# A sequence block with attention and experts on one core: the places of the filler pieces between attention units

**Profiler page.** The page is one execution under the profiler, slowest core; times in us unless marked ns, Lnnn a source line. Parts: engine busy times, 40 slices in busy tenths (PEclk is TensorE's granted clock), DMA queues, the critical chain, the costliest instruction groups (busy, mean ns, idle before and its releaser), DMA issues. The chain is left out here.

```text
span 595.9 us, 11646 instructions
## 1 busy us (share of the span) xinstructions
PE 464.7 (78%) x3206; PEld 222.8 (37%) x3213; DVE 374.2 (63%) x1239; ACT 338.2 (57%) x464; POOL 184.4 (31%) x239
## 2 busy tenths in 40 slices
PE   4623786899989879998987998989995149999960
PEld 1412342344335324433533433433332126655540
DVE  7575474768766687865867785531153815767781
ACT  3200654758866676885775786769893224443430
POOL 3000431201363331335341226342115200344354
PEclk9766797989999999998999998779997559999995
DMA  3003121421031202113112102121003542232311
GB/s 115 18 0 104 62 64 64 147 82 51 27 101 60 90 29 79 51 39 112 59 53 70 54 27 80 70 74 36 1 1 104 197 127 56 77 95 80 89 54 35
DMA packets 28253, 40.73 MB, mean 68 GB/s; under 512 B 3176, under 2 KB 15656, under 8 KB 28208
## 3 DMA queue, kind: packets, MB, share of 16 engines
q1 hardware_dynamic: 24144, 32.03, 17.1%
q0 software_dynamic: 2816, 6.89, 3.5%
q10 hardware_dynamic: 1248, 1.29, 0.7%
HBM read 24.60 MB, written 15.57 MB: 67 GB/s over the span
## 5 line engine op out<-in xcount | busy, mean ns | idle before, releaser
L684 ACT ACTIVATE probs<-scores 128x1024 f32<-128x1024 f32 (+1 forms) x320 | 278.5, 941 | 109.5 <-PE scores L1219 108.1
L1238 PE MATMUL outputs<-probs,v_pad 128*32 128x512 f32 (+3 forms) x1536 | 165.3, 519 | 17.9 <-POOL probs L611 13.9
L1219 PE MATMUL scores<-qT,kT 64*128 64x512 f32 (+3 forms) x768 | 136.7, 417 | 26.6 <-ACT probs L684 15.2
L611 POOL TENSOR_SCALAR_AFFINE_SELECT probs<-probs 128x512 f32<-128x512 f32 x128 | 83.7, 667 | 236.7 <-ACT probs L684 236.5
L1219 PEld LDWEIGHTS scores<-qT,kT 64*128 64x128 f32 x768 | 65.6, 192 | 135.1 <-ACT probs L684 93.5
L649 POOL DMA_INDIRECT out<-oT,number_out x40 | 38.8, 969 | 72.9 <-DVE oT L1086 63.8
L1238 PEld LDWEIGHTS outputs<-probs,v_pad 128*32 128x32 f32 x1536 | 34.5, 111 | 64.5 <-issue 30.0
L980 DVE STREAM_TRANSPOSE oT<-outputs 128x512 f32<-128x512 f32 x32 | 22.5, 707 | 47.2 <-PE outputs L1238 43.9
L1289 PE MATMUL scores<-probs,oT 128*128 x80 | 45.7, 654 | 1.0 <-ACT oT L735 0.5
L583 POOL DMA_INDIRECT xs_rows<-routed,slot x32 | 33.6, 1050 | 16.4 <-DVE slot L937 7.9
L722 ACT ACTIVATE oT<-scores 128x256 f32<-128x256 f32 x40 | 15.4, 384 | 38.2 <-PE scores L1290 32.5
(11 more groups left out here) (180 smaller groups left out, 604.3 us busy)
## 6 DMA issues: line engine op xcount, KB each, us to landing
qT<-q_spill SPq DMA_DIRECT2D x128, 64.0 KB
stage<-xs_rows SPq DMA_DIRECT2D x42, 130.0 KB, 2.0
q_spill<-q_parts SPq DMA_DIRECT2D x16, 256.0 KB, 3.0
kT<-k_spill SPq DMA_DIRECT2D x64, 64.0 KB
stage<-in_uT SPq DMA_DIRECT2D x8, 256.0 KB, 5.0
k_spill<-k_parts SPq DMA_DIRECT2D x32, 64.0 KB
probs<-in_W SPq DMA_DIRECT2D x1, 2048.0 KB, 11.0
xs_rows<-zero_rows SPq DMA_DIRECT2D x1, 1300.0 KB, 12.7
```

Of the source, the lines that this page charges most:

```text
L611: nc.gpsimd.affine_select(out=pr, in_=pr, pattern=[[0, GH], [1, P]], compare_op=ALU.is_ge, fill=0.0, base=0, channel_multiplier=-1).then_i ...
L684: nc.scalar.activation(dst, S2[n % 2][:, :, 0:w], ACT.Exp, scale=float(HD) ** -0.5).then_inc(scores_read, 1)
L1219: ins = mm(S2[n % 2][:, m, at:at + w], kT[rows, g, P * i:P * i + P], qT[rows, pair, g, CH * (c + 1) - w:CH * (c + 1)], start=True, stop=Tr ...
L1238: ins = mm(O[unit["out"] % 2][32 * j:32 * j + 32, CH - w:CH], v_pad[:, i, g, :], probs[:, u % PROBS, j, at:at + w], start=unit["first"], s ...
```

**Starting point.**

- time, median of 3 runs: 597.22 us (594.92 to 598.58)
- profiled execution: 597.69 us, span 595.9 us
- mean granted clock of TensorE: 0.898
- busy share: TensorE, VectorE, ScalarE, GpSimd: 78%, 63%, 57%, 31%
- busy time of the exponentials (L684): 278.5 us
- busy time of the weighted sums (L1238) and of the scores (L1219): 165.3 and 136.7 us
- busy time of the masks (L611): 83.7 us in 128
- busy time of the scatters (L583): 33.6 us in 32

**Task.**

```python
x = L0_attn_u                                     # (4, 1024, 128)
x = layernorm(x + ssm(x))                         # u W_in.T, a scan x = lam*x + (1-lam)*u, then W_out, + u*D
h = rmsnorm(x)                                    # then q (16 heads of 8), k, v (4 groups), rope, rmsnorm of q and k
out = softmax(causal(q k.T / sqrt(8))) v          # grouped: 4 query heads share a key head
out = out * sigmoid(out Wg + bg)
x1 = x + out Wo + bo
h2 = rmsnorm(x1); top1 = argmax(h2 Wr + br)       # 8 experts, one per token
y = (u1 * sigmoid(u2)) W2[top1] + b2              # u1, u2 = halves of h2 W1[top1] + b1
x = layernorm(x + x1 + y)
```

**Modification.** Only the tables of places are changed; every instruction is still there, and the order in which the engines meet them differs. `AT_P1` and `AT_A0` (the first half of the first block) stay.

```diff
-AT_C = dict(norm=0, gate=8, proj01=18, proj23=21, keep=56, rank=45, scatter0=61, scatter1=61.5, scatter2=67, scatter3=67.5)
-AT_A = dict(up0=2, up1=5, z=30, x1T=57, qkv01=61, qkv23=65, qT=88, kT=92)
-
-AT_A1 = dict(up0=0, up1=2, z=8, x1T=25, qkv01=28.5, qkv23=32, qT=79, kT=83)
-AT_C0 = dict(norm=3, gate=24, proj01=36, proj23=39, keep=75, rank=76, scatter0=80, scatter1=80.5, scatter2=84, scatter3=84.5)
+AT_C = dict(norm=0, gate=8, proj01=18, proj23=21, keep=50, rank=45, scatter0=87.5, scatter1=87.6, scatter2=91, scatter3=91.1)
+AT_A = dict(up0=0, up1=5, z=30, x1T=57, qkv01=61, qkv23=65, qT=88, kT=92)
+
+AT_A1 = dict(up0=2, up1=7, z=30, x1T=56, qkv01=60, qkv23=63, qT=88, kT=92)
+AT_C0 = dict(norm=0, gate=8, proj01=18, proj23=21, keep=53, rank=45, scatter0=58, scatter1=58.1, scatter2=63.5, scatter3=63.6)
```

**Estimate beforehand.** TensorE was taken to set the pace in the attention blocks, each gap and the clock behind it costing time. Mask waits, clock and returning key waits gave 597.2 - 10.5 - 4 + 2 = 585 us, range 577 to 594.

**Effect.** Change in run time: -1.2%.

| | before | after |
|---|---|---|
| time, median | 597.3 us (594.92 to 598.58) | 589.66 us (588.64 to 590.71) |
| ratio, 95% interval | | 0.9877 (0.9839 to 0.9914) |
| span of the profiled execution | 595.9 us | 587.2 us |
| mean granted clock of TensorE | 0.898 | 0.904 |

The kernel became 7.6 us faster, inside the forecast range, but the likeliest case had been 12 us.

A forecast was written before the change was run, and what follows sets the result against it.

The forecast's parts named there:

- the likeliest case: Whole kernel: 585 us predicted against 597.2 us; faster by over 1% was given a chance of 0.72.
- TensorE sets the pace, and scatters ahead of masks make it wait: Attention blocks: TensorE runs almost without a gap; two scatters of about 1 us each stand ahead of a mask on GpSimd.
- every mask wait counted in full: Weighted sums' waits for GpSimd's masks, 13.9 us in 12: about three quarters caused by scatters, so 10.5 us gone.
- no wait of size stands there: Projections spread over two units: this gives VectorE room, but with no sizeable wait there, no gain was counted.
- The clock term: Behind two or three of the mask waits: a slow TensorE clock spared, 4 us more, estimated from one dip.
- Waits that come back: Second half of a block: queries and keys turned five units after their projection, new waits for normalized keys, about 2 us back.
- Late keys: Second half's spill and stacking too late for the next block: 16 us over three blocks, about 604 us; slower had chance 0.08.

**Why the forecast held in direction and missed in size.**

**Main cause.** The kernel became faster (597.3 to 589.66 us) because of what happens at the ends of the attention blocks. There, two scatters stood ahead of a mask on GpSimd, TensorE waited 1.5 to 2.3 us for the mask, and behind the waits at the ends of the second and third blocks it ran at the low clock for a while (0.50 in the windows wholly inside), which cost about 1.5 and 4.5 us more. Measured between the same exponentials of the two profiles, the starts of the three blocks behind these ends became 8.7 us shorter, more than the whole stretch of attention (6.1 us). The change cures this twice. It takes the scatters away: with the new second half alone, which moves them and the other pieces of that half, the kernel took 589.21 us (0.9864). And, where a next sequence follows, it puts one projection of 1.1 us into the gap: with that single move alone the kernel took 593.6 us (0.9915), and no slow stretch stood behind the end of the second block. Both work on the same waits, so the gains don't add up; the whole change has 0.9877. With the scatters and the residual sum of the second half put back into the changed kernel it took 593.0 us (0.9934), 3.3 us more; about half of the idle time that came back was for masks (5.6 to 8.2 us), the rest for the keys. No run moved the scatters of the second half by themselves, so their share alone is not shown.

**TensorE sets the pace, and scatters ahead of masks make it wait: right.** In the trace the mask waits fell from 13.9 to 5.6 us. The forecast had 10.5 us gone, measured were 8.3 us. The missing part stands in two places: at the very end of attention 1.57 of 2.25 us stayed though no scatter stands there any more, and at the end of the second block a new wait of 1.03 us came, where a pair of masks took 2.22 us. Added up in the two profiles, 8.3 us of mask waits and 2.8 us of clock were gained and 2.7 us of waits for the keys lost: 8.4 us (the medians differ by 7.6 us), where the forecast had 10.5, 4 and 2, which makes 12.5 us.

**The step that failed: every mask wait counted in full.** The scatters of the first half, moved alone, changed nothing (599.89 us, 1.0001), though 2.8 us of idle time were gone. Behind their mask waits of about 1.45 us stands the turning of the queries, which waits for VectorE's rope chain. With TensorE there earlier, the wait for the keys rose from 1.08 to 1.41 us, which took back a part. The clock took the rest. In that kernel's profile the low clock cost about 3 us more than in the old one's: 3.3 us more at the first two block ends, whose order had not been touched, 1.7 us more behind one of the two waits for the keys, and less elsewhere. One of twelve executions of that kernel had a higher mean clock (0.91 against 0.892 to 0.895) and took 591.3 us. So the waiting was removed, and whether it paid hung on the clock; what sets the clock's pattern is not shown.

**The second wrong step: "no wait of size stands there" for the spread projections.** The order inside a unit had been overlooked: pieces of the second unit of a block stand behind the weighted sum that waits for the mask, pieces of the first unit ahead of it. So moving the first projection by one unit is worth 5.0 us alone (598.59 to 593.6), while the move of the first half's scatters alone brought nothing. The waits for masks hardly fell by it (13.9 to 13.4 us in total). In its profile 3.4 us of gain lie at the two block ends whose order changed, where the slow stretch of the second end is gone, and 2.6 us lie where nothing had moved. Nothing in the runs shows that it relieved VectorE.

**The clock term: mis-sized.** The forecast had 4 us returned, worked out from one slow stretch. Two waits had a slow clock behind them, as forecast, but they were dearer: the slow stretches behind the second and third ends had cost 1.5 and 4.5 us, and both are gone. But new ones stand in the middle of the second and third blocks, behind waits of 1.41 us for the keys, and cost 1.6 and 1.7 us, and with smaller differences elsewhere 2.8 us were left (18.0 to 15.1). The Trainium skill, "TensorE: Matmul & The Clock Gate", section "Part 1: The HAM clock gate", says that the low clock is the resting state and that activity lifts it. The trace agrees: windows that lie wholly in a slow stretch show 0.50 and those outside 1.00, and the slow stretches of the attention blocks begin in waits of TensorE or just behind them. Which wait is followed by one was not the same from kernel to kernel: before the change one of 1.99 us was not, one of 1.51 us was. A wait of 1.39 us in the first half of the first block, where all eight kernels have the same order, had a slow stretch in five profiles and none in three. So a part of each clock term is luck, and so is it that the forecast's 4 us came near the total.

**Waits that come back: right.** New waits for the keys in the second half were forecast at 2 us and measured at 2.7 us (0.77, 0.95 and 0.95 us). When queries and keys were turned one unit later, the kernel took 584.26 us (0.9782), 5.4 us better than the changed kernel, though idle time fell by only 2.2 us; the clock term of that profile, the fastest of four executions, is 7.3 us smaller. **Late keys: not seen.** The wait for stacked keys was 9.9 us before and 9.2 us after.

**Left open.** Whether the earlier output stage by itself brings anything was not isolated. The changed kernel with its scatters put back (0.9934) is not better than the early projection alone (0.9915), so nothing in the runs asks for it. Why the second half alone is as fast as the whole change is explained by the overlap and by the clock of single executions; the latter was not averaged over several profiles.

**What to carry to other kernels.**

When an engine that takes its work in order waits, ask what stands behind the wait that could stand ahead of it: here one projection of 1.1 us, moved ahead of the weighted sum that waits for the mask, gained 5.0 us of 599. A wait counts less where a later wait on another chain absorbs a part of it, so follow the order to the next meeting point before adding its length to a sum. And two remedies for the same wait are worth less than their sum: the new tables of the first and of the second half brought 5.5 and 8.8 us alone, and 7.6 us together.

**What was not expected of the hardware.**

After waits of 1.3 to 2 us the clock was low in some places, and that cost as much as the wait or more: behind one of 1.51 us the four matmuls of two projections took 3.78 us at 0.50 against 1.98 us at 1.00. Removing 2.2 us of idle time, by turning queries and keys later, went with 5.4 us of time.

GpSimd and VectorE were slower beside each other: one step of the rope chain took 1.22 us beside GpSimd's residual sum and 0.24 us without, and a pair of masks on GpSimd took 2.22 us beside two VectorE instructions on 128x512 elements and 1.23 us elsewhere. The Trainium skill, "GPSIMD Engine Reference", section "1. Specifications", says that GpSimd shares its way to SBUF with VectorE and competes with VectorE instructions that read two SBUF inputs. The step of the rope chain reads one tensor twice, and the trace agrees.
